# The gate of the first layer's experts: one Silu on ACT in place of Sigmoid and a product on Pool

**Profiler page.** The page is one execution under the profiler, slowest core; times in us unless marked ns, Lnnn a source line. Parts: engine busy times, 40 slices in busy tenths (PEclk is TensorE's granted clock), DMA queues, the critical chain, the costliest instruction groups (busy, mean ns, idle before and its releaser), DMA issues. The chain is left out here.

```text
span 2071.4 us, 37335 instructions
## 1 busy us (share of the span) xinstructions
PE 1838.5 (89%) x15780; PEld 1615.2 (78%) x15780; DVE 1319.8 (64%) x1605; ACT 907.7 (44%) x1340; POOL 250.2 (12%) x132
## 2 busy tenths in 40 slices
PE   4999999999856987999996998998699898889887
PEld 4888888889755766898885887887599886777775
DVE  5666667666657755878883446445569546587774
ACT  3434333433326332555452227225333434576774
POOL 0232232322210001222220000000200000000011
PEclk9999999999977997999997999999899999799998
DMA  5200000000031332554543110100145303477763
GB/s 208 93 22 22 12 22 11 22 22 2 1 127 61 132 134 89 177 173 173 178 167 127 32 31 4 41 21 2 67 165 183 120 21 124 175 292 266 282 247 129
DMA packets 38658, 216.28 MB, mean 104 GB/s; under 512 B 5344, under 2 KB 5600, under 8 KB 14832
## 3 DMA queue, kind: packets, MB, share of 16 engines
q1 hardware_dynamic: 37360, 205.76, 28.4%
q0 software_dynamic: 1152, 8.39, 1.1%
HBM read 213.61 MB, written 0.52 MB: 103 GB/s over the span
## 5 line engine op out<-in xcount | busy, mean ns | idle before, releaser
L149 DVE TENSOR_TENSOR w_lo<-raw,w_hi 128x2048 fp32r<-128x2048 f32 x132 | 301.3, 2291 | 129.5 <-ACT w_hi L141 123.0
L141 ACT CAST w_hi<-raw 128x2048 fp32r<-128x2048 f32 x130 | 246.7, 1908 | 240.1 <-PE psum L164 147.1
L162 PE MATMUL psum<-xt_hi,w_hi 128*128 128x256 f32 x976 | 285.2, 292 | 31.6 <-DVE w_lo L149 19.5
L163 PE MATMUL psum<-xt_lo,w_hi 128*128 128x256 f32 x976 | 281.1, 288 | 0.0
L164 PE MATMUL psum<-xt_hi,w_lo 128*128 128x256 f32 x976 | 280.9, 288 | 0.0
L162 PEld LDWEIGHTS psum<-xt_hi,w_hi 128*128 128x128 f32 x976 | 192.3, 197 | 38.8 <-issue 21.8
L163 PEld LDWEIGHTS psum<-xt_lo,w_hi 128*128 128x128 f32 x976 | 192.3, 197 | 0.2
L164 PEld LDWEIGHTS psum<-xt_hi,w_lo 128*128 128x128 f32 x976 | 192.0, 197 | 0.0
L1648 DVE TENSOR_REDUCE at_mx<-psum 128x2 f32<-128x512 f32 x128 | 79.6, 685 | 135.3 <-PE psum L1748 135.3
L162 PE MATMUL psum<-x_ct_hi,x_wk_hi 128*128 128x256 f32 x512 | 148.4, 290 | 4.4 <-DVE x_ct_lo L629 4.4
L163 PE MATMUL psum<-x_ct_lo,x_wk_hi 128*128 128x256 f32 x512 | 144.9, 283 | 0.0
(11 more groups left out here) (331 smaller groups left out, 4410.2 us busy)
## 6 DMA issues: line engine op xcount, KB each, us to landing
raw<-in_weights SPq DMA_DIRECT2D x174, 1024.0 KB, 4.9
x_raw<-in_ctx SPq DMA_DIRECT2D x32, 512.0 KB, 3.6
a_bv<-in_a_bv SPq DMA_DIRECT2D x1, 2048.0 KB, 7.2
x_cos<-in_cos SPq DMA_DIRECT2D x1, 1024.0 KB, 6.8
x_sin<-in_sin SPq DMA_DIRECT2D x1, 1024.0 KB, 8.8
residual<-in_x SPq DMA_DIRECT2D x1, 512.0 KB, 3.6
x_bias<-in_x_bo SPq DMA_DIRECT2D x2, 256.0 KB, 7.8
a_bias<-in_a_bo SPq DMA_DIRECT2D x2, 256.0 KB, 6.6
```

Source lines behind the costliest of these rows:

```text
L141: act.copy(to, self.raw[:, first % RAW]).then_inc(self.hi_ready, 1)
L149: dve.tensor_tensor(to, self.raw[:, first % RAW], hi.bitcast(F32), ALU.subtract)\
L162: pe.matmul(out, lhs[0], rhs[0], start=first, stop=False)
L163: pe.matmul(out, lhs[0], rhs[1], start=False, stop=False)
```

**Timings so far.**

| what | us |
|---|---|
| time before, median of 3 runs (lowest to highest) | 2075.62 (2074.25 to 2079.34) |
| the profiled execution's own time, its span | 2073.28, 2071.4 |
| PE busy in the span | 1838.5 |
| the experts' loop, first `glu` to start of last `h` | 807.5 to 1087.9 |
| in 850 to 900 us: PE, DVE, ACT, Pool busy | 48.26, 41.23, 24.14, 12.82 |
| start of one matmul of an up to the next, around 925 us (an up has 48) | 0.12 |
| cast of `w_hi`, median around 830 to 1085 us | 1.91 |
| cast of `h_hi` | 0.62 |
| Sigmoid of `sig`, one (its table is loaded once, 1.28 us) | 0.63 |

**Task.**

```python
LIMIT, ALPHA = 7.0, 1.702
def _swiglu(h):
    x_glu = jnp.minimum(h[..., ::2], LIMIT)
    x_lin = jnp.clip(h[..., 1::2], -LIMIT, LIMIT)
    return x_glu * jax.nn.sigmoid(ALPHA * x_glu) * (x_lin + 1.0)
def body(acc, ew):                      # over E = 8 experts, every one on all 256 tokens
    w1, b1, w2, b2, we = ew             # w1 512 x 2048, w2 1024 x 512, float32
    h = _swiglu(t @ w1 + b1)
    y = h @ w2 + b2
    return (acc + we[:, None] * y, None)
```

**Patch.** ACT takes Silu(ALPHA·glu), which is ALPHA·glu·sigmoid(ALPHA·glu). DVE's last product multiplies it by 1/ALPHA and by the clipped `lin`. The +1 of the linear half goes into the bias once, ahead of the loop, and the bounds of the clip move by 1. Pool's product and its buffer go.

```diff
-            @block.gpsimd
-            def _(pool):
-                with pool.Fori(0, W1 * E // 2) as j:
-                    for q in range(2):
-                        pool.wait_ge(sig_ready, j * 2 + (q + 1))
-                        pool.tensor_tensor(gated[:, q], glu[:, q], sig[:, q], ALU.mult).then_inc(gated_ready, 1)
...
-                    act.activation(sig[:, q], glu[:, q], ACT.Sigmoid, scale=ALPHA).then_inc(sig_ready, 1)
+                    act.activation(sig[:, q], glu[:, q], ACT.Silu, scale=ALPHA).then_inc(sig_ready, 1)
...
-                act.wait_ge(b1_ready, 16)
+                act.wait_ge(b1_plus, 1)
...
-                    dve.tensor_scalar(lin[:, q], lin[:, q], LIMIT, -LIMIT, ALU.min, ALU.max).then_inc(lin_ok, 1)
+                    dve.tensor_scalar(lin[:, q], lin[:, q], LIMIT + 1.0, 1.0 - LIMIT, ALU.min, ALU.max).then_inc(lin_ok, 1)
                     dve.wait_ge(lin_ok, s + 1)
-                    dve.wait_ge(gated_ready, s + 1)
-                    dve.scalar_tensor_tensor(h[:, q], lin[:, q], 1.0, gated[:, q], ALU.add, ALU.mult).then_inc(h_ready, 1)
+                    dve.wait_ge(sig_ready, s + 1)
+                    dve.scalar_tensor_tensor(h[:, q], sig[:, q], 1.0 / ALPHA, lin[:, q], ALU.mult, ALU.mult).then_inc(h_ready, 1)
...
                 dve.wait_ge(b1_ready, 16)
+                b1_lin = b1.rearrange("p e (n x) -> p e n x", x=2)[:, :, :, 1]
+                dve.tensor_scalar(b1_lin, b1_lin, 1.0, None, ALU.add).then_inc(b1_plus, 1)
```

More of the change, by code:

```diff
@@ L1279, in experts_0 @@
         sig = sb("sig", [P, 2, 2, T])
-        gated = sb("gated", [P, 2, 2, T])
         h = sb("h", [P, 2, 2, T])
@@ L1284, in experts_0 @@
         b1_ready, glu_ready, lin_ready, lin_ok = sem("b1_ready"), sem("glu_ready"), sem("lin_ready"), sem("lin_ok")
-        sig_ready, gated_ready, h_ready, hi_ready, lo_ready = sem("sig_ready"), sem("gated_ready"), sem("h_ready"), sem("h_hi_ready"), sem("h_lo_ready")
+        sig_ready, b1_plus, h_ready, hi_ready, lo_ready = sem("sig_ready"), sem("b1_plus"), sem("h_ready"), sem("h_hi_ready"), sem("h_lo_ready")
         y_out = sem("ey_out")
```

**Effect.** The edit saved 1.1% of the run time.

The changed kernel takes 2052.88 us (median of 4 runs, 2049.72 to 2055.59) against 2075.18 us for the kernel before in the same comparison: ratio 0.9889, 95% interval 0.9871 to 0.9906. It is 22.3 us faster by the medians; 15 us and 2056 to 2067 us had been forecast.

A forecast was written before the change was run, and what follows sets the result against it. PE was the busiest engine but was held back by a slower ring of ACT and DVE. Savings of 13 + 1.1 + 1, about 15 us, took 2075.6 to 2060.6 us, range 2056 to 2067 us.

The forecast's parts named there:

- The main cause: DVE's clip beside Pool's product: the engines hinder each other, so the clip takes 1.52 us; without Pool's work, 0.42 us.
- The clip would fall to 0.42 us, and the turn to 5.85 us: ACT and DVE between ups: without Pool's work the clip drops from 1.52 us, the turn from 6.95 us, level with PE.
- Silu costs what Sigmoid costs, with no more table loads, and the addition to the bias a fraction of a microsecond: ACT's function and the bias: no notable added cost; extra table loads, 1.28 us each, were the strongest way to slower.
- Pool's product is not in the ring: Pool's multiplication, 2.14 us, ends about when the clip does and is not itself part of the ACT and DVE cycle.
- The last wait for `h` would shrink by 2.1 us: PE's 4.2 us wait for the last low part of `h`: shrinks by one clip, 1.1 us, and DVE's lag, 1 us.
- The waits for weights are worth 13 of 14.0 us: PE's 16 waits for low parts of weight tiles, between 800 and 1100 us: nearly all go, saving some 13 us.

**Why the forecast had the right cause and too small a gain.**

**The main cause.** While Pool's product ran, DVE's clip could not run. In the kernel before, a product began at 940.62 and ended at 942.76 us; the clip began at 941.54 and ended at 943.05, 0.29 us after it, though alone it takes 0.42 us. That made one turn of the ring of ACT and DVE (`h`, its cast, the cast of the weights, their subtraction, the clip, the next `h`) 6.95 us, against 5.8 us of PE for an up tile (48 matmuls), so PE came to wait for weights. Without work on Pool the turn is 5.85 us, PE runs through, and its stage, the first layer's experts, is 19.8 us shorter. Of these, 18.3 us lie in the 17 turns of the ring that were held up; 1.4 us are the first `h`, whose clip was not held up and which waited for Pool's first product. Two runs show the main part. With an idle product put back on Pool at the old moment, read by nobody, the kernel took 2073.1 us against 2075.9 us before the change. With the same idle product begun once `h` was made, it took 2052.8 us, where the changed kernel takes 2052.9 us.

The Trainium skill, page "SBUF — State Buffer", section "Who interferes with whom", says that VectorE and GpSimd share a pair of SBUF ports as an exclusive lock: whichever instruction issues first holds it to its end, and the other blocks fully. The traces agree in both directions: the clip ended 0.28 to 0.29 us after Pool's work; and Pool's product, 1.29 us with DVE free of such work, took 2.14 us when it began 1.00 us ahead of the end of the weights' subtraction, which kept its 2.29 us. Both ended about 0.15 us earlier than a block up to the other's recorded end would give (0.42 us behind that end, and 1.00 + 1.29 = 2.29 us); no run tells why.

**The clip would fall to 0.42 us, and the turn to 5.85 us.** Right: 0.42 and 5.85 us.

**Silu costs what Sigmoid costs, with no more table loads, and the addition to the bias a fraction of a microsecond.** Right: 0.627 against 0.628 us, one load of 1.28 us in both, and 0.20 us.

**Pool's product is not in the ring.** Wrong, though it left the sum as it was, since the sum went by PE's waits. The product ended 0.29 us before the clip, and the clip could only end after it, so both were in the way: with the clip left out and the product kept, the turn was still 6.66 us and the kernel took 2071.2 us. With the product's result no longer waited for, but Pool still busy, it was 6.70 us, and the 0.25 us to 6.95 us are those by which this idle product is shorter than the old one. Only with Pool clear of the clip did the turn fall to 5.85 us. At the first `h` the product alone was in the way: DVE waited 1.49 us for it, and `h` began 14.3 us into the stage; in the changed kernel, and with the idle product that nobody waits for, it began after 12.9 us.

**The last wait for `h` would shrink by 2.1 us.** Right: from 4.2 to 2.1 us.

**The waits for weights are worth 13 of 14.0 us.** This term of the sum was mis-sized, and it is the step that failed. All these waits went, but they were worth 17.5 us by the starts of PE's matmuls (2.90 us in the five ups at the start, 14.64 us from there to the last two downs). The row of waits counts from the modelled end of the last matmul, which lies after the time at which the next could have started: a matmul of an up lasts 0.28 us in the trace, but one starts every 0.12 us. In one expert the two waits showed 0.51 + 1.24 = 1.75 us, while from start to start the seams shrank by 2.07 us and the whole expert from 36.2 to 34.03 us, by 2.17 us. With 16 waits in the row, about 0.2 us were missing at each: 0.16 us by the modelled ends, the rest in slower matmuls right behind a wait (0.49 us for the first of a down in place of 0.40 us). The Trainium skill, page "Perfetto Trace Analysis", section "Identifying the Most-Contended Engine", says that matmul busy time is a poor measure of how near TensorE is to its limit, as its instructions are pipelined. The trace agrees that it misleads: by busy time PE was idle for 36.19 - 34.45 = 1.74 us an expert, and 2.17 us were won. The section also says that pipelined instructions look smaller in the trace; in this profile, whose matmul ends are modelled, they look longer, 0.28 us for a pace of 0.12 us.

The profile before held a better sum. Of the 31 turns from one `h` to the next, 17 are ring turns of 6.92 to 7.01 us (the others hold a down and take 10.9 to 11.2 us in both kernels); at 1.10 us each they give 18.7 us, and the 1.49 us that the first `h` waited for Pool come on top: 20.2 us. Measured, the way from the first `h` to the last went from 274.4 to 256.1 us, 18.3 us, as a ring turn shrank by 0.89 to 1.10 us; the way to the first `h` shrank by 1.4 us and the way behind the last by 0.1 us, 19.8 us in all. The other kernels fit: from the first `h` to the last it was 271.1 us with the idle product beside the clip and 269.9 us with the clip left out. These are 15.0 and 13.8 us over the changed kernel, at turns longer by 0.85 and 0.81 us: again about 17 turns.

**What is left.** Taking 19.8 us from the 2075.6 us that the forecast began with gives 2055.8 us, just under its range; the medians differ by 22.3 us, the two profiled executions by 19.2 us. Runs of one and the same kernel lie 5.6 to 8.4 us apart, and the longer ones have the lower mean granted clock: the kernel before took 2073.05 us at 0.951 and 2081.47 us at 0.945. The stage itself varies as well. Its last down, behind the last wait for `h`, ran at a granted clock of 0.79 in the kernel before, 0.77 in the changed one and 1.00 in the run with the later product, whose stage was 1.3 us shorter than the changed kernel's. The last 2 to 3 us lie within such differences; no run here puts them to a cause. The range was also too narrow at its lower end for such a spread.

**What to carry to other kernels.**

Where the waits of a pipelined PE are to be priced, compare starts: how much later the next matmul starts than PE's pace would have it, or count the turns that the slower ring sets and multiply by the shortening of one turn, and look at the first turn by itself; in this kernel the rows of waits gave 14.0 us where 17.5 us were to be had. Where an instruction on DVE takes three times as long as its twin without Pool's company, as the clip did (1.52 against 0.42 us), ask whether Pool holds it up; here moving Pool's work to another moment was worth as much as taking it away. And two works that end together have to be judged together: leaving the clip out gained only the 0.3 us between their ends, while taking away the work that held the other up gained 1.10 us a turn.

**What the runs showed of the hardware that was not expected.**

The hold-up is not only the clip's. Beside Pool's idle product the subtraction for the low part of `h`, with two inputs in SBUF, grew from 0.68 to 0.90 us (median). At the first `h` of the run with that product at the old moment, where it began 0.03 us ahead, DVE's product for `h` took 1.56 us in place of 0.69 us. Pool's own work is held as well: the idle product took 1.04 us beside DVE's reads of PSUM and 1.89 us when it began during the subtraction of the weights, which was never slowed by it (2.28 to 2.29 us in every run). And the mean granted clock of a whole run lay between 0.945 and 0.951 for one and the same kernel, whose times lay 8.4 us apart.
